# Row transfers of a graph kernel in two parts, and four node-product copies moved behind the near keys

### Which function is being tuned?

```python
row, col = (edge_index[0], edge_index[1])
for l in range(L):                                   # L = 2
    out_self = x @ Ws[l] + bs[l]
    neigh = x[row] @ Wn[l] + bn[l]
    logits = x[col] @ Wa[l, :D] + neigh @ Wa[l, D:] + ba[l]
    score = jax.nn.sigmoid(logits)[:, None]
    agg = jax.ops.segment_sum(neigh * score, col, num_segments=num_nodes)
    ssum = jax.ops.segment_sum(score, col, num_segments=num_nodes)
    h = jax.nn.gelu(out_self + agg / (ssum + 1e-06), approximate=False) + x
    x = _layer_norm(h, gamma[l], beta[l])
...
x = _layernorm(x + _L0_gnn_ref(x, edge_index, ...), axis=-1)
...
h = features @ kernel
msgs = edge_vals[:, None] * h[edge_col]
out = jax.ops.segment_sum(msgs, edge_row, num_segments=features.shape[0])
return jax.nn.relu(out + bias)
...
x = _layernorm(x + _L1_gnn_ref(x, ..., edge_weight, src, dst), axis=-1)
```

### Which lines change?

Every listed transfer of 125 partition rows is issued as two, one of rows 0 to 111 and one of rows 112 to 124, and the semaphore counts are raised to match. This holds for the edge lists, the features, the table stores, the first layer's two bias rows and the output; the second layer's parameters, gamma and beta stay as they were. On VectorE, the near keys come after five of the nine node-product copies, and the other four copies after them.

```diff
+        ROWS = ((0, 112), (112, P))
+        LOADS = [16 * 9, 16 * 13]
...
-            sp.dma_start(dst_e, dst.rearrange(by_k, k=K)).then_inc(dst_in, 16)
-            sp.dma_start(prev_e[1:P], dst[0:E - K].rearrange(by_k, k=K)).then_inc(dst_in, 16)
...
-            sp.dma_start(x_rows, x.rearrange("(p t) d -> p t d", p=P)).then_inc(x_in_s, 16)
-            sp.dma_start(wgt_e, edge_weight.rearrange(by_k, k=K)).then_inc(wgt_in, 16)
+            for r0, r1 in ROWS:
+                sp.dma_start(dst_e[r0:r1], dst.rearrange(by_k, k=K)[r0:r1]).then_inc(dst_in, 16)
+            for r0, r1 in ((0, 112), (112, P - 1)):
+                sp.dma_start(prev_e[1 + r0:1 + r1], dst[0:E - K].rearrange(by_k, k=K)[r0:r1]).then_inc(dst_in, 16)
...
+            for r0, r1 in ROWS:
+                sp.dma_start(x_rows[r0:r1], x.rearrange("(p t) d -> p t d", p=P)[r0:r1]).then_inc(x_in_s, 16)
+            for r0, r1 in ROWS:
+                sp.dma_start(wgt_e[r0:r1], edge_weight.rearrange(by_k, k=K)[r0:r1]).then_inc(wgt_in, 16)
...
-            sp.dma_start(xs[:], x.rearrange(tiles, p=P)).then_inc(xs_in, 16)
+            for r0, r1 in ROWS:
+                sp.dma_start(xs[r0:r1], x.rearrange(tiles, p=P)[r0:r1]).then_inc(xs_in, 16)
...
-                sp.dma_start(out.rearrange(tiles, p=P)[:, t.start:t.stop, :], so[:, t.start:t.stop, :]).then_inc(out_ok, 16)
-            sp.wait_ge(out_ok, 16 * BANKFULS)
+                for r0, r1 in ROWS:
+                    sp.dma_start(out.rearrange(tiles, p=P)[r0:r1, t.start:t.stop, :], so[r0:r1, t.start:t.stop, :]).then_inc(out_ok, 16)
+            sp.wait_ge(out_ok, 32 * BANKFULS)
...
-            act.dma_start(z_table.rearrange(by_rows, b=T), both_e).then_inc(z_out, 16)
+            for r0, r1 in ROWS:
+                act.dma_start(z_table.rearrange(by_rows, b=T)[r0:r1], both_e[r0:r1]).then_inc(z_out, 16)
...
-            copy_units(FIRST_UNITS)
+            copy_units(FIRST_UNITS[:5])
...
             keys(near_z, 0, NEAR, quot[:, 0:NEAR, :])
+            copy_units(FIRST_UNITS[5:])
             wide_weights(1)
```

More of the change, by code:

```diff
@@ L388, in gnn_kernel @@
         tiles = "(t p) d -> p t d"
-        LOADS = [16 * 7, 16 * 13]
+        ROWS = ((0, 112), (112, P))
+        LOADS = [16 * 9, 16 * 13]
         KEYS_AT = 5
@@ L496, in _ @@
             by_k = "(p k) -> p k"
-            sp.dma_start(dst_e, dst.rearrange(by_k, k=K)).then_inc(dst_in, 16)
-            sp.dma_start(prev_e[1:P], dst[0:E - K].rearrange(by_k, k=K)).then_inc(dst_in, 16)
-            sp.dma_start(src_e, src.rearrange(by_k, k=K)).then_inc(src_in, 16)
-            sp.dma_start(x_rows, x.rearrange("(p t) d -> p t d", p=P)).then_inc(x_in_s, 16)
-            sp.dma_start(wgt_e, edge_weight.rearrange(by_k, k=K)).then_inc(wgt_in, 16)
+            for r0, r1 in ROWS:
[3 more added lines that the diff above has]
+            for r0, r1 in ROWS:
+                sp.dma_start(src_e[r0:r1], src.rearrange(by_k, k=K)[r0:r1]).then_inc(src_in, 16)
+            for r0, r1 in ROWS:
+                sp.dma_start(x_rows[r0:r1], x.rearrange("(p t) d -> p t d", p=P)[r0:r1]).then_inc(x_in_s, 16)
+            for r0, r1 in ROWS:
+                sp.dma_start(wgt_e[r0:r1], edge_weight.rearrange(by_k, k=K)[r0:r1]).then_inc(wgt_in, 16)
             sp.dma_start(wideN[:, 1, 0:D], Wn[1]).then_inc(w_in[1], 16)
@@ L520, in _ @@
                 early = T - JT
-                sp.dma_start(x_in[:, 0:early, :], x.rearrange(tiles, p=P)[:, 0:early, :]).then_inc(x0_in, 16)
+                for r0, r1 in ROWS:
+                    sp.dma_start(x_in[r0:r1, 0:early, :], x.rearrange(tiles, p=P)[r0:r1, 0:early, :]).then_inc(x0_in, 16)
                 sp.wait_ge(B_mm, END[NJ - 1] + FREE_B)
-                sp.dma_start(x_tail, x.rearrange(tiles, p=P)[:, early:T, :]).then_inc(x0_in, 16)
+                for r0, r1 in ROWS:
+                    sp.dma_start(x_tail[r0:r1], x.rearrange(tiles, p=P)[r0:r1, early:T, :]).then_inc(x0_in, 16)
             with sp.If(fast == 0):
@@ L530, in _ @@
                 sp.wait_ge(fin_ok, q + 1)
-                sp.dma_start(out.rearrange(tiles, p=P)[:, t.start:t.stop, :], so[:, t.start:t.stop, :]).then_inc(out_ok, 16)
-            sp.wait_ge(out_ok, 16 * BANKFULS)
-            sp.wait_ge(z_out, 16)
-            sp.wait_ge(w_out, 16)
+                for r0, r1 in ROWS:
+                    sp.dma_start(out.rearrange(tiles, p=P)[r0:r1, t.start:t.stop, :], so[r0:r1, t.start:t.stop, :]).then_inc(out_ok, 16)
+            sp.wait_ge(out_ok, 32 * BANKFULS)
+            sp.wait_ge(z_out, 32)
+            sp.wait_ge(w_out, 32)
         def spread(pool, k, b, n):
@@ L552, in _ @@
             nc.gpsimd.memset(minus_half[:], -0.5).then_inc(half_ok, 1)
-            pool.wait_ge(z_out, 16)
+            pool.wait_ge(z_out, 32)
             pool.wait_ge(bidx_ok, 1)
@@ L558, in _ @@
                                         bass.IndirectOffsetOnAxis(bidx[:, c:c + 1], 0)).then_inc(near_in if c < NEAR else far_in, 16)
-            pool.wait_ge(w_out, 16)
+            pool.wait_ge(w_out, 32)
             for c in range(COLS):
@@ L837, in features_turned @@
                 else:
-                    pe.wait_ge(x_in_s, 16)
+                    pe.wait_ge(x_in_s, 32)
                 for q in range(BANKFULS):
@@ L1063, in _ @@
             act.dma_start(wa1[:, 0:1], Wa[0, 0:D].unsqueeze(1)).then_inc(w_in[0], 16)
-            act.dma_start(biasN[:, 0, 0:D], bn[0].partition_broadcast(P)).then_inc(w_in[0], 16)
+            for r0, r1 in ROWS:
+                act.dma_start(biasN[r0:r1, 0, 0:D], bn[0].partition_broadcast(r1 - r0)).then_inc(w_in[0], 16)
             act.dma_start(ba_b[:, 0:1], ba[0:1].partition_broadcast(P)).then_inc(w_in[0], 16)
             act.dma_start(wideS[:, 0, :], Ws[0]).then_inc(w_in[0], 16)
-            act.dma_start(biasS[:, 0, :], bs[0].partition_broadcast(P)).then_inc(w_in[0], 16)
+            for r0, r1 in ROWS:
+                act.dma_start(biasS[r0:r1, 0, :], bs[0].partition_broadcast(r1 - r0)).then_inc(w_in[0], 16)
             by_rows = "(p b) w -> p (b w)"
             act.wait_ge(z_ok, 1)
-            act.dma_start(z_table.rearrange(by_rows, b=T), both_e).then_inc(z_out, 16)
+            for r0, r1 in ROWS:
+                act.dma_start(z_table.rearrange(by_rows, b=T)[r0:r1], both_e[r0:r1]).then_inc(z_out, 16)
             act.wait_ge(scaled_ok, 1)
@@ L1077, in _ @@
             act.wait_ge(parts_ok, 2)
-            act.dma_start(w_table.rearrange(by_rows, b=T), parts_e.rearrange("p k j -> p (k j)").bitcast(F32)).then_inc(w_out, 16)
+            for r0, r1 in ROWS:
+                act.dma_start(w_table.rearrange(by_rows, b=T)[r0:r1], parts_e.rearrange("p k j -> p (k j)").bitcast(F32)[r0:r1]).then_inc(w_out, 16)
             def features_copied(l):
@@ L1092, in _ @@
             act.sem_inc(A_ev, FREE_AEV)
-            act.wait_ge(z_out, 16)
-            act.wait_ge(w_out, 16)
+            act.wait_ge(z_out, 32)
+            act.wait_ge(w_out, 32)
             act.wait_ge(rows_ps, 1)
@@ L1198, in vector_part @@
                 dve.wait_ge(gelu_ok, c + 1)
-                dve.wait_ge(xs_in, 16)
+                dve.wait_ge(xs_in, 32)
                 mark(nc.vector.tensor_tensor(y, y, u, ALU.add))
@@ L1228, in vector_part @@
                 marked(dve)
-                dve.wait_ge(x0_in, 32)
+                dve.wait_ge(x0_in, 64)
                 mark(nc.vector.tensor_tensor(y, y, x_tail if j == NJ - 1 else x_in[:, t0:t0 + JT, :], ALU.add))
@@ L1455, in _ @@
             dve.wait_ge(prev_0, 1)
-            dve.wait_ge(dst_in, 32)
+            dve.wait_ge(dst_in, 64)
             first_of = [v.rearrange("p (b e) -> p b e", e=BLOCK)[:, :, 0] for v in (dst_e, prev_e)]
@@ L1460, in _ @@
             nc.vector.tensor_scalar(above, wins, samp[:], None, ALU.is_gt).then_inc(above_ok, 1)
-            dve.wait_ge(src_in, 16)
+            dve.wait_ge(src_in, 32)
             nc.vector.scalar_tensor_tensor(both_e, dst_e, float(N), src_e, ALU.mult, ALU.add).then_inc(z_ok, 1)
@@ L1479, in _ @@
             nc.vector.tensor_scalar(bidx[:], bidx_f[:], float(LASTB), float(BLOCK), ALU.min, ALU.mult).then_inc(bidx_ok, 1)
-            dve.wait_ge(wgt_in, 16)
+            dve.wait_ge(wgt_in, 32)
             link(nc.vector.tensor_scalar(scaled, wgt_e, SCALE, BOUND, ALU.mult, ALU.min))
```

### Where does the old version spend its time?

One profiled execution on the slowest core, in us unless ns is written; L12 is line 12 of the kernel. 1 busy time (PEld: TensorE's weight loads), 2 busy tenths in 40 slices (PEclk: granted clock), 3 DMA queues, 4 the chain that ended last, 5 costly groups with the idle time before them and its releaser, 6 DMA issues.

```text
span 896.0 us, 21214 instructions
## 1 busy us (share of the span) xinstructions
PE 725.4 (81%) x8662; PEld 621.8 (69%) x8662; DVE 755.9 (84%) x1140; ACT 550.5 (61%) x981; POOL 86.0 (10%) x82
## 2 busy tenths in 40 slices
PE   2246488877788679999889995699999999999992
PEld 2234488777678679989879885677677777777761
DVE  2359899999999987776797879989999999999945
ACT  0206766786767767686877784475565565555544
POOL 1367100010000000000021101100000000000003
PEclk9867599999999999999999997799999999999996
DMA  3331000000000001000000000000000000000002
GB/s 115 124 96 27 10 1 1 2 1 1 1 2 2 1 4 55 15 1 1 2 1 1 2 1 1 1 3 1 3 2 0 0 0 0 0 0 1 2 1 75
DMA packets 15230, 12.56 MB, mean 14 GB/s; under 512 B 2488, under 2 KB 13889, under 8 KB 15028
## 3 DMA queue, kind: packets, MB, share of 16 engines
q1 hardware_dynamic: 11847, 8.65, 3.1%
q0 software_dynamic: 2080, 1.69, 0.8%
q10 hardware_dynamic: 1226, 1.13, 0.4%
HBM read 9.03 MB, written 2.40 MB: 13 GB/s over the span
## 4 chain that ended last, share of the span: by engine, by line
PE 41%; DVE 36%; ACT 7%; SPq 6%; issue 6%; POOL 2%; DMA 1%; DVEq 0%; ACTq 0%
DVE hot L1140 15%; PE ps L762 14%; PE ps L626 11%; DVE score_bufs L1157 10%; PE ps L742 7%; PE ps L751 5%; SPq L511 2%; DVE nb L1300 2%; PE ps L605 2%; ACT score_bufs L924 2%; DVE stats L1204 1%; POOL rstd L539 1%; ACT xs L936 1%; SPq L506 1%; ACT L924 1%
## 5 line engine op out<-in xcount | busy, mean ns | idle before, releaser
L626 PE MATMUL ps<-nb,score_bufs 125*125 125x129 f32 x2500 | 316.7, 281 | 65.7 <-DVE score_bufs L1157 64.2
L626 PEld LDWEIGHTS ps<-nb,score_bufs 125*125 125x125 f32 x2500 | 293.9, 191 | 82.7 <-DVE score_bufs L1157 70.1
L1140 DVE TENSOR_TENSOR hot<-edge_pairs,iota 128x3200 f16<-128x3200 bf16 (+1 forms) x252 | 319.2, 1311 | 17.0 <-PE ps L605 10.3
L924 ACT ACTIVATE score_bufs<-ab,nb 125x625 f32<-125x625 f32 x250 | 197.8, 819 | 49.6 <-PE ps L626 48.9
L1157 DVE TENSOR_TENSOR score_bufs<-score_bufs,arena 125x625 f32<-125x625 f32 x250 | 194.0, 802 | 37.1 <-ACT score_bufs L924 36.4
L762 PE MATMUL ps<-arena,hcur 125*128 125x500 f32 (+1 forms) x350 | 146.4, 544 | 0.2 <-ACT arena L1003 0.2
L1003 ACT COPY arena<-ps 125x500 f32<-125x500 f32 (+1 forms) x175 | 85.9, 537 | 82.6 <-PE ps L751 82.1
L910 ACT CAST arena<-ps 125x450 uint8<-125x450 f32 x189 | 84.6, 528 | 65.4 <-PE ps L605 65.3
L995 ACT ACTIVATE arena<-ps 125x450 f32<-125x450 f32 x189 | 90.0, 527 | 55.0 <-PE ps L742 54.5
L742 PEld LDWEIGHTS ps<-nb,hot 128*128 128x128 f16 x3150 | 94.9, 97 | 27.8 <-issue 17.0
L742 PE MATMUL ps<-nb,hot 128*128 128x50 f16 x3150 | 97.9, 186 | 18.0 <-DVE nb L1300 11.7
(11 more groups left out here) (126 smaller groups left out, 406.2 us busy)
## 6 DMA issues: line engine op xcount, KB each, us to landing
so<-in_x_dram SPq DMA_DIRECT2D x1, 1562.5 KB
xs<-in_x_dram SPq DMA_DIRECT2D x1, 1562.5 KB
out_dram<-so SPq DMA_DIRECT2D x6, 250.0 KB
hot<-in_x_dram SPq DMA_DIRECT2D x1, 1250.0 KB
arena<-in_dst_dram SPq DMA_DIRECT2D x1, 390.6 KB
arena<-in_src_dram SPq DMA_DIRECT2D x1, 390.6 KB
arena<-in_edge_weight_dram SPq DMA_DIRECT2D x1, 390.6 KB
edge_numbers<-arena ACTq DMA_DIRECT2D x1, 390.6 KB
```

The source lines that it names most:

```text
L626: last = pe.matmul(ps[0:P, SUM_BANK[c] + k // 3, (k % 3) * (D + 1):(k % 3 + 1) * (D + 1)], SC[n % RING][:, k * P:(k + 1) * P], nbl[:, r, 0 ...
L924: nc.scalar.activation(SC[n % RING], ab[:, j * JC:(j + 1) * JC], ACT.Sigmoid, bias=NB[l][:, r, B:B + 1]).then_inc(B_s, 1)
L1140: return nc.vector.tensor_tensor(to.rearrange("q w (v u) -> q w v u", u=2), at.rearrange("q (w u) -> q w u", u=2).unsqueeze(2).to_broadcas ...
```

### How fast was the old version?

| | before |
|---|---|
| time, median of 3 runs | 900.01 us (899.57 to 901.93) |
| profiled execution: its time, and its span | 897.92 us, 896.0 us |
| busy: TensorE matmul, VectorE, ScalarE | 725.4, 755.9, 550.5 us |
| bytes read and written | 9.03 MB, 2.40 MB |
| chain that ended last: TensorE, VectorE, sync queue | 41%, 36%, 6% |

### Faster or slower?

Change in run time: -2.8%.

The changed kernel takes 875.71 us (median of 4 runs, 873.58 to 878.32), against 900.62 us for the kernel before beside it: a ratio of 0.9724, with a 95% interval of 0.9694 to 0.9755. That is 24.9 us less. The profiled execution took 873.58 us, with a span of 871.8 us; before it was 897.92 us and 896.0 us, so the two traces account for 24.2 us.

A forecast was written before the change was run, and what follows sets the result against it. The prediction took transfers, not engines, to bound the first 64 us. Its terms, 25 us at the start plus 3 at the output drain minus 2 for extra issues, gave 26 us less: 874 us, range 864 to 886 us.

The forecast's parts named there:

- the loads, not the engines, set the start: First 64 us: transfers bound it, not engines; the one-hots would begin at about 39 us, 25 us earlier.
- the rate would be 2.5 to 3 times as high: Loads at the start: 2.5 to 3 times the rate, edge weights and store down at 14 to 17 us.
- the same rate on all of them: Loads at the start: about 20 GB/s per busy engine, kept on all sixteen, would be some 300 GB/s.
- the doubled issues would cost about 2 us at the start: Start, sync queue: extra issues of some 0.35 us each eat about 2 us.
- VectorE's work of 23.6 us between the weights and the one-hots would stay: VectorE, 33.88 to 63.92 us: own work and engine waits, 23.6 us without the 6.40 us load wait, stay.
- the moved copies are worth nothing to 1 us: VectorE at the start: the moved copies change the order, not the amount of work; nothing to 1 us.
- the faster drain of the output saves about 3 us: Last 6 us, no engine busy, output draining at a share of 0.26: a faster drain saves about 3 us.
- the time could rise to 904 us: Whole kernel: engines together can't move more than now, doubled issues add about 4 us, 904 us; slower 0.02.

### Why was the prediction right?

The forecast was 874 us, between 864 and 886, and the kernel takes 875.71 us, 24.9 us less than before. The main cause is the one forecast: a transfer of 125 partition rows runs on five of the sixteen DMA engines, and one of 112 on all of them, so VectorE's waits for loads at the start fell from 32.4 to 10.5 us. Counted in the traces, never more than 5 of the features' packets of 12,800 bytes, one for each row, were in flight with 125 rows, and 15.3 on average with 112. That it is the rows and not the cutting in two is shown by the kernel with parts of 115 and 10 rows, which has as many transfers and the same moved copies and takes 901.67 us, no better than the 899.54 us of the kernel before beside it; with parts of 120 and 5 rows it took 875.70 us in its one execution. Which of the split transfers at the start brings how much was not tried.

The Trainium skill, page "DMA: Bandwidth & Descriptors", section "Why a DMA increments its semaphore by 16 and not by 1", states that the number of engines is the largest one up to 16 that divides the slowest dimension of both sides, here the rows. The traces agree: at most 5 of these packets in flight with 125 rows and with 115, at most 15 with 120, and mostly 15 or 16 with 112. The same page, under "Rules for kernel authors", advises against two transfers to disjoint partition halves, since both halves would spread over all sixteen engines anyway. That reason does not hold for 125 rows, whose one transfer used five; cut in two as 112 and 13 the kernel became 24.9 us faster.

Point by point:

- *That the loads, not the engines, set the start, and that the whole way to the first one-hots would move.* Right. VectorE's waits for transfers fell from 32.4 to 10.5 us, and the one-hots began 21.6 us earlier. All of it lasted to the end: from the flag that ends the start to ScalarE's last instruction it is 784.3 us, against 785.1 us.
- *That the rate would be 2.5 to 3 times as high, some 300 GB/s, with the edge weights there at 14 to 17 us.* Too large, and this is the term that was mis-sized. The rate went from 108 to 204 GB/s in the first 15 us and from 128 to 225 GB/s in the next, 1.9 and 1.8 times. The step that failed was "the same rate on all of them": per busy engine it was 108 / (0.33 x 16) = 20 GB/s before, and 204 / (0.81 x 16) = 16 GB/s and 225 / (1.04 x 16) = 14 GB/s after. So the weights came at 19.37 us, and the start gave 21.6 us where 25, less 2 for the issues, were put down.
- *That the doubled issues would cost about 2 us at the start.* As time on the sync queue it was right: SyncE begins to issue the load of the edge weights at 4.27 us, where it was 2.25 us before. What this costs the kernel was not isolated. With parts of 115 and 10 rows, which pay for the issues and gain little, the one-hots begin 0.5 us later than before, and the whole kernel is 0.05% to 0.32% slower, 0.4 to 2.9 us. So how far a smaller cost made up for the smaller gain stays open.
- *That VectorE's work of 23.6 us between the weights and the one-hots would stay, less a wait of 6.4 us.* Right: 23.0 us, without the wait.
- *That the moved copies are worth nothing to 1 us.* Right: with the order of the copies undone alone the kernel took 876.88 us, in a range that overlaps with that of the changed one, and the stretch from the weights to the one-hots was 0.2 us longer.
- *That the faster drain of the output saves about 3 us.* The mechanism was right, the size was 2.0 us: the end shrank from 6.1 to 4.1 us, and with the output stores whole again alone it was back at 6.2 us and the time at 878.01 us. By the traces the sum is 21.5 us at the start, 2.0 at the end and 0.8 in between, where 23, 3 and nothing were put down.
- *That the time could rise to 904 us if the engines together could not move more than five of them did.* This did not happen: they moved 1.8 to 1.9 times as much at the start. The kernel with parts of 115 and 10 rows, where the rate stays at 113 and 127 GB/s, comes nearest to that case: 901.67 us.

### What carries over to other kernels?

Read the DMA share beside the rate in a stretch that waits for loads: a share that stands at 5/16 for long means idle DMA engines, not a full memory path, and then the row count of the transfers is the first thing to look at. Where its largest divisor up to 16 is small, as the 5 of 125, cut off a few rows so that the larger part has a large one; 16 and 15 were tried here and did equally well, others were not. Two transfers with the wrong row counts gain nothing. Do not price such a change with the full ratio of the engines: here the start got 1.8 to 1.9 times the rate for 3.2 times as many. And count it only where a wait for these transfers is on the path.

### What did the runs show of the hardware?

With all sixteen engines busy at the start each moved less than when five were: 14 to 16 GB/s against 20 GB/s. That is not only the mix of transfers: a 12,800-byte packet of the features took 484 ns (median) with 125 rows on five engines, and 782 ns with 112 rows on sixteen, which is 26 and 16 GB/s for each engine. The short packets of 512 bytes, in which the features are read a second time in mid-kernel, lost nothing at best: that load, which is alone, ran at 108 to 110 GB/s on five engines, and after the change at about 348 GB/s for 1.2 us, 16/5 of that. A packet took 27 ns (median) in both. Then it went at 241 GB/s, with packets of 39 ns, and why it fell was not tried and stays open. It is not the spreading alone: in the kernels with the order of the copies undone and with the output stores whole, whose copy of this load is the same, the rate stood at about 345 GB/s for 1.5 and 2 us and did not then settle at 241.

The Trainium skill, page "DMA: Bandwidth & Descriptors", section "Specifications", gives about 358 GB/s as the limit that the memory sets one core. The best stretches, 345 to 348 GB/s, lie just under it, while the 204 to 241 GB/s of the others lie well below, so that limit by itself does not explain those.
